# Sparse search: the sum of the flags in the second slot of a group instead of the first

## The edit

TensorE's two flag matmuls stand in slot 1 instead of slot 0, behind all that slot 0 has: the mask's scores, the exponential's scores and the value sums of a chunk. VectorE makes the masks of slots 0 and 1 before it reads the flags. The 16 tiles are spread over slots 2 to 12 instead of 1 to 12.

```diff
-FINALS = (0, 1, 1, 2, 1, 1, 2, 1, 1, 2, 1, 1, 2, 0, 0, 0)
+FINALS = (0, 0, 1, 2, 1, 2, 1, 2, 1, 2, 1, 2, 1, 0, 0, 0)
...
-                        if finals(g) and s == 0:
+                        if finals(g) and s == 1:
                             o = to(pe, g, "flag")
                             wait(pe, s_cfin, g - 1)
                             pe.matmul(o[0:1, 0:TILES], one[:, :], fail[:, r % 2, :], start=True, stop=False)
...
                     tile = 0
-                    for s in range(1, 13):
+                    for s in range(2, 13):
                         for _ in range(FINALS[s]):
                             if general:
                                 below(tile)
...
                 def emit(g, r, batch):
                     q = r % 2
                     masks(g, 0)
+                    masks(g, 1)
                     if not finals(g):
                         tile = 0
-                        for s in range(1, 13):
+                        for s in range(2, 13):
                             for _ in range(FINALS[s] if scores(g) else 0):
                                 copy(g, q, tile)
                                 tile += 1
```

## The computation

```python
Q = heads(x @ Wq + bq); K = heads(x @ Wk + bk); V = heads(x @ Wv + bv)
scores = jnp.einsum('bhqd,bhkd->bhqk', Q, K) / np.sqrt(d)
k_keep = int(s * (1.0 - SPARSITY))            # 51
vals, idx = jax.lax.top_k(scores, k_keep)
sparse = jnp.zeros((n, s), scores.dtype).at[rows, idx.reshape(n, k_keep)].set(vals.reshape(n, k_keep))
attn = jax.nn.softmax(sparse, axis=-1)
out = jnp.einsum('bhqk,bhkd->bhqd', attn, V)
```

## Where the time went without the edit

| | |
|---|---|
| median of 3 executions | 3847.52 us (3843.99 to 3857.57) |
| the profiled execution, its own time | 3852.68 us |
| its span | 3850.9 us |
| mean granted TensorE clock | 0.697 of full speed |
| busy in the span | PE 2834.1 us, DVE 2482.8 us, ACT 2441.5 us, POOL 418.3 us |
| `se_low` (L1082), once a group, first and last of 32 | 1143.7 and 2949.5 us |
| 1800 to 1900 us: busy of 100 us | PE 71.55, DVE 79.62, ACT 92.91, POOL 20.66; granted clock 0.59 |

### One profiled run, no edit

The page is one execution under the profiler, slowest core; times in us unless marked ns, Lnnn a source line. Parts: engine busy times, 40 slices in busy tenths (PEclk is TensorE's granted clock), DMA queues, the critical chain, the costliest instruction groups (busy, mean ns, idle before and its releaser), DMA issues. The chain is left out here.

```text
span 3850.9 us, 64395 instructions
## 1 busy us (share of the span) xinstructions
PE 2834.1 (74%) x16047; PEld 1143.5 (30%) x16047; DVE 2482.8 (64%) x5487; ACT 2441.5 (63%) x5574; POOL 418.3 (11%) x1498
## 2 busy tenths in 40 slices
PE   6888887997725777777757677675676755988877
PEld 4665665775500111111111111111111231222234
DVE  3455553334527877877868778777787435677755
ACT  2444333332369999999969999997896232566630
POOL 0000000001012222221212222211121010000000
PEclk8888888998655555555555555555555666899998
DMA  1000000001730010010000100100000043111100
GB/s 54 2 2 2 2 2 23 1 0 31 240 89 20 26 31 24 22 31 26 19 23 24 31 26 19 31 26 20 26 16 22 2 148 111 42 48 47 44 12 22
DMA packets 132815, 133.35 MB, mean 35 GB/s; under 512 B 16872, under 2 KB 115464, under 8 KB 132432
## 3 DMA queue, kind: packets, MB, share of 16 engines
q1 hardware_dynamic: 132432, 129.49, 11.6%
HBM read 73.73 MB, written 54.53 MB: 33 GB/s over the span
## 5 line engine op out<-in xcount | busy, mean ns | idle before, releaser
L1194 ACT ACTIVATE se_junk<-se_score,se_nt 128x512 bf16<-128x512 f32 x2048 | 1450.8, 719 | 50.2 <-DVE se_score L1224 37.8
L1148 PE MATMUL se_g_p<-se_stack_q,se_stack_k 54*128 54x512 bf16 x512 | 296.9, 580 | 374.9 <-DVE se_drop L1308 373.3
L1308 DVE TENSOR_SCALAR se_drop<-se_g_p 128x512 bf16<-128x512 f32 x512 | 351.3, 686 | 172.0 <-PE se_g_p L1148 164.5
L1235 DVE SCALAR_TENSOR_TENSOR se_work<-se_score,se_ext 128x512 f32<-128x512 f32 x512 | 381.0, 744 | 116.2 <-issue 113.5
L1201 ACT ACTIVATE se_w<-se_h_p 128x512 f32<-128x512 f32 x512 | 303.5, 593 | 215.7 <-PE se_h_p L1158 215.2
L1618 DVE TENSOR_REDUCE dn_stat<-dn_s_p 128x1 f32<-128x512 f32 x512 | 324.1, 684 | 132.2 <-PE dn_s_p L1560 129.1
L1194 ACT ACTIVATION_READ_ACCUMULATOR se_junk<-se_score,se_nt 128x1 f32 x2048 | 408.7, 200 | 0.0
L1224 DVE TENSOR_SCALAR_CACHE_REDUCE se_score<-se_cb 128x512 f32<-128x512 f32 x512 | 345.2, 677 | 94.3 <-PE se_cb L1129 65.8
L1242 DVE MAX8 se_ext<-se_work 128x8 f32<-128x512 f32 x512 | 351.8, 687 | 4.7
L1598 ACT ACTIVATE dn_e<-dn_h_p 128x1024 f32<-128x1024 f32 x256 | 252.3, 1023 | 146.9 <-PE dn_h_p L1551 143.4
L1129 PE MATMUL se_cb<-se_score_k,se_score_q 48*128 48x512 bf16 x512 | 278.4, 587 | 82.3 <-DVE se_score L1224 49.9
(11 more groups left out here) (304 smaller groups left out, 4251.8 us busy)
## 6 DMA issues: line engine op xcount, KB each, us to landing
parts<-ps_part SPq DMA_DIRECT2D x144, 128.0 KB, 2.3
se_stack_k<-parts SPq DMA_DIRECT2D x128, 96.0 KB, 2.7
parts<-pd_part SPq DMA_DIRECT2D x96, 128.0 KB, 2.4
v_store<-ps_v SPq DMA_DIRECT2D x8, 1024.0 KB, 4.5
se_vq<-v_store SPq DMA_DIRECT2D x32, 256.0 KB, 2.7
v_store<-pd_v SPq DMA_DIRECT2D x8, 1024.0 KB, 4.9
dn_vq<-v_store SPq DMA_DIRECT2D x32, 256.0 KB, 2.6
se_score_q<-parts SPq DMA_DIRECT2D x64, 96.0 KB, 2.3
```

The lines of the kernel that those rows point to most:

```text
L1148: pe.matmul(g_p[:, :], stack_k[rows_of(i, STAT), q, SIDE_MASK, i // 2, at], stack_q[rows_of(i, STAT), q, i // 2, :], start=True, stop=True ...
L1194: act.activation(junk[:, n % 2, :], score[:, p, col, :], ACT.Sign, bias=nt[:, p, col:col + 1], accum_out=cs[:, p, rnd, col:col + 1]).then_ ...
L1235: dve.scalar_tensor_tensor(work[:, j % 2, :], score[:, q, j, :], ext[:, q, j, 0:1], score[:, q, j, :], ALU.is_lt, ALU.mult).then_inc(s_fin, 1)
L1308: dve.tensor_scalar(drop[:, ch % 2, i, :], g_p[:, :], 0.0, None, ALU.is_lt).then_inc(s_mk, 1)
```

## Expected

ScalarE and VectorE share the pace; on VectorE's loop +1.6 (flags), -0.6 (mask) and -0.47 (slack) give about +0.6 us in each of 32 groups, 19 us with later masks: 3866 us, range 3838 to 3888.

## On the chip

The kernel now needs 1.5% more time.

| | before | after |
|---|---|---|
| median of 4 executions each | 3852.55 us (3843.99 to 3871.36) | 3911.97 us (3890.3 to 3944.2) |
| ratio | | 1.0152, 95% interval 1.0117 to 1.0187 |
| span of the profiled execution | 3850.9 us | 3914.2 us |
| search, first to last `se_fail` write of GpSimd | 1145.55 to 2951.01: 1805.5 us | 1151.07 to 3007.68: 1856.6 us |

The kernel became 1.5% slower. Of the 63.3 us between the two spans, 51.2 us lie in the search; the rest lies where the code is the same, and executions of the kernel after alone lie up to 54 us apart.

A forecast was written before the change was run, and what follows sets the result against it.

The forecast's parts named there:

- +1.6 us to the value sums alone: TensorE, slot 0: the flag sum falls behind slot 0's value sums, so the flags come 1.6 us later per group.
- slot 1's mask leaves the filled stretch: VectorE: slot 1's mask moves out of its filled stretch, taking 0.60 us off its loop in each group.
- spending the slack: Group's tail: slot 14's scores end at 1866.70, ScalarE takes them at 1867.17; this 0.47 us offsets VectorE's delay.
- The saving at the head: Slot 0's mask and exponential stop waiting for flags; most of ScalarE's 3.6 us would go if nothing else held it.
- some masks come later: Slots with tiles: one and a half tiles per slot instead of four in three delays some masks; +0.6 us allowed in all.
- The way it named to the other side: Larger tail slack in most groups, ScalarE's early start kept: 1 us in each of 32 groups, 3815 us; faster 0.17.

## Review

### Why the prediction had the direction right and the size wrong

**The outcome.** The kernel went from 3852.55 to 3911.97 us, a ratio of 1.0152 (1.0117 to 1.0187). The forecast was 3866 us with a range of 3838 to 3888 us: slower, but by a third of what it was. Most of it is the period of a group in the search, the time from one fail write of GpSimd to the next: 57.00 us before, 58.98 us after, in the mean of 26 ordinary groups each. From the first to the last fail write the search took 51.2 us longer, of 63.3 us between the two profiled spans.

**The main cause: VectorE starts its filled stretch later.** Between GpSimd's fail write and the first tile of a group, VectorE needs the flags. After the change they were copied 3.58 us behind the fail write instead of 1.85, +1.73 us. The flag sum now waits behind slot 0's exponential scores and value sums on TensorE and begins 1.79 us behind the fail write in the mean instead of 0.38, and VectorE then first waits for slot 1's scores and makes slot 1's mask. The prediction gave +1.6 us to the value sums alone and nothing more to the mask; the sum came 1.41 us later and the copy another 0.32 us behind it, so its total is right partly by luck. It also said that slot 1's mask leaves the filled stretch, from the first tile to the pick behind the last one, -0.60 us; the stretch became 0.61 us shorter. With slot 1's mask alone put back behind the branch, the flags were copied at 2.10 us and the period fell to 58.10 us, ratio to before 1.0092: taking 0.6 us out of the filled stretch costs 1.5 us ahead of it, since making the mask first is what puts its scores ahead of the flags.

**The first step that failed: spending the slack.** The prediction took off 0.47 us, by which ScalarE was behind slot 14's scores in one group of the kernel before. That slack could not be used. In the kernel before, ScalarE waits at the head of each group for exponential scores that hang on VectorE, the last time in slot 3; from there on its own work, nearly without a gap (0.03 us of waits), sets when it reaches the last count. VectorE late by x makes ScalarE late by x as well. With the flag sum moved alone, flags and first tile came 1.00 us later, ScalarE's waits grew from 3.31 to 4.53 us, the tail of the group (from slot 13's mask to the end of slot 15's exponential) stayed (6.41 and 6.43 us), and the period grew by 1.00 us, ratio 1.0101. The saving at the head came to nothing, as the prediction expected: the waits in slots 0 to 2, 0.79, 0.51 and 0.77 us, did vanish, and the one in slot 3 grew from 1.22 to 3.19 us. When the scores of tile 2 were taken out of slot 3, that wait fell to 1.00 us and 2.09 us appeared in slot 6, with the period nearly unchanged at 58.91 us. The kernel after is tied later still. With its list ScalarE reaches slot 3's exponential 6.26 us behind VectorE's first step instead of 8.78, as only the copy of tile 0 and not that of tile 1 stands ahead of it, and it then waits for VectorE's work again, 0.99 us in slot 9 and 0.33 us in slots 13 and 14. All six kernels with this list or a variant of it have the wait in slot 9, of 0.87 to 1.35 us; the two with the old list have none.

**The second: the end of the group, which was not in the sum.** Of the new list the prediction said only that some masks come later. It has 15 tiles done by slot 11 where the old one had 14, so slot 11's mask, slot 12's exponential scores and the value sums behind them start later against VectorE's end: 1.52 us ahead of its pick in the mean instead of 2.96. Slot 13's scores, the transposes and slot 14's scores follow them. The tail became 6.90 us instead of 6.41, +0.49 us. With the list changed alone it was 7.25 us, and that kernel took 1.0082 times the time before although its flags came at the old 1.85 us. With only the last two entries of the new list swapped, the tail was 6.36 us and the period 58.28 us, 0.69 us less than after the change.

The late value sums cost the most where TensorE's clock is low at the transposes behind them. In a group of the kernel before the granted clock was 0.95 of full speed in 1861.3 to 1863.4 us, and the eight transposes took 1.09 us; in a group after it was 0.50 (the 1.2 GHz level) from 1887.0 to 1894.1 us, and they took 1.97 us. The slow transposes stand in 12 of the 26 groups before and in 10 after. Before, the tail is 6.39 us with them and 6.42 without; after, it is 7.43 us with them and 6.57 without, so most of the +0.49 us comes from those ten groups. With the two entries swapped back, 21 of 26 groups had slow transposes, and the tail was 6.35 us with them and 6.36 without. With the list changed alone it was 7.39 us in the 19 groups with slow transposes and 6.86 in the other seven. Early value sums leave room for slow transposes; late ones lengthen the tail by themselves, and the low clock adds to it.

**The third: the gap between flags and first tile, taken as fixed.** It grew by 0.47 us, from 4.57 to 5.04. In this gap VectorE loads the flag and jumps, and one packet of instructions comes in over DMA. In one group before, six loads of the stacks were issued from 1821.84 us on, just as the gap ended at 1822.01; after the change TensorE reads the last of the old stacks earlier, and the loads fall into the gap. With these loads held back until VectorE's first step, the gap was 4.52 us again and the period 58.33 us in the one execution of that kernel. The two groups in which a flag was raised do not take the jump: VectorE was idle for 0.9 us ahead of their first tile in both kernels, where the others had 3.75 us before and 4.22 after. The Trainium skill says in "Runtime: NRT & Kernel Launch", section "Instruction fetch mechanics", that a taken branch whose target is not in the engine's present window must wait for a DMA fetch of it; the instruction packet in the gap of every ordinary group and the 0.9 us without the jump agree.

**The sum.** +1.73 for the flags, +0.47 for the gap, -0.61 and -0.04 for the filled stretch and the pick, +0.49 for the tail and -0.06 behind it make +1.98 us, 51.4 us in 26 groups. The prediction had +1.6 - 0.6 - 0.47, which is +0.53, and allowed +0.6 with the later masks: it lacks 0.47 of slack, 0.47 of gap and 0.49 of tail, three shares of nearly one size. The flag sum moved alone cost 1.00 us a group and the list alone 0.95 us. The way it named to the other side, ScalarE keeping its early start, did not come about: its waits grew by 1.55 us. What stays open is the 12 us of the two spans' difference outside the search; no experiment aimed at it.

### What to carry to other kernels

When two saturated engines hand work to each other once in every period, slack read at one meeting point is not free: look for a place where the one waits for the other earlier in the same period, as both shift together from there. A wait that shrinks when work is moved, while the period stays, was a symptom; split the period at fixed events in both traces, and the causes show as stretches that grew. Moving one item on an in-order engine also moves what it released (here a burst of loads, and value sums at the far end of the group), so price these before a reordering is called local.

### What the runs showed of the hardware

A register load with a taken jump left VectorE idle for 3.7 us in the mean (3.6 to 3.9) with the kernel's own loads held back, and for 4.2 us (3.8 to 4.8) with six 96 KB loads issued into it; where the jump was not taken it was 0.9 us. In every ordinary group of the kernels before, after and with the loads held back, a packet of instructions starts 1.8 to 2.5 us into the gap. That VectorE waits for this packet, and that the loads hold it up, is inferred from these figures.
